# A decoder block on one core: three of sixteen heads' softmax levels turned by TensorE, queries turned by DMA in 64-row halves, and small steps of a tile moved

## The chip, the core and the metric

One core of a Trainium2 chip. The time is the device time of one execution of the whole program in microseconds; less is better. The kernel before took 596.62 us in the median of three runs (596.43 to 601.62). TensorE (PE) multiplies and turns, VectorE (DVE), ScalarE (ACT) and GpSimd (POOL) do the elementwise work, and SyncE (SP) issues the DMAs. Each engine works through its own list of instructions in order; semaphores join them.

## What is computed

`x` has 4 sequences of 256 tokens with 256 features, 1024 tokens in all. Three blocks follow each other, each behind a layer norm: causal self-attention, cross-attention against `ctx_2048`, and a feed-forward layer with ternary weights. The change lies in the cross-attention:

```
q = (x @ Wq + bq), 16 heads of 16 features, scaled;   k, v = cond @ Wkv + bkv
q, k, v rounded to 127 levels a row (v: a column)
attn = softmax(q k^T) over all 1024 keys of the batch
attn = round(attn / s) * s,  s = max(attn) / 255
x = x + (attn @ v) @ Wp + bp
```

## The kernel before, in words

The 1024 tokens are eight tiles of 128 rows. The self-attention runs over 64 units of two heads and fills the first half of the program; in its last units (a plan of numbered slots) the keys and values of the cross-attention and the queries of tile 0 are made. The feed-forward layer ends the program.

The cross-attention is one loop over `n` from 0 to 127: tile `t = n // 16`, head `h = n % 16`. Per head TensorE makes scores (L1651, two products of 512 keys) into one of three PSUM banks `ps_x`; VectorE takes the row maximum (`x_max`, L1205); GpSimd makes the bias (`x_bias`, L632); ScalarE takes the exponential (`x_exp`, L873), which writes 128 x 1024 levels of 16 bits, scaled so that they come out rounded. SP turns these levels with a DMA transpose (L502), and six steps later TensorE multiplies them with the values (`x_pv`, L1698, eight products of 16 columns into `ps_z`). `levels` has four buffers (`LV`), `levelsT` eight (`LT`). The scores of head n wait for the exponential of head n-3, since they share a bank.

Keys and queries are held as rounded numbers split so that bf16 holds them: 48 rows a head (`ST`, three parts of 16). Two neighbouring heads share 96 rows of keys; the queries of one of them stand in their 48 rows and the other 48 are zero. `q_round` (L1194) writes these into `q_cols`, TensorE turns them as steps `qs0` and `qs1` (L1560), eight transposes each, and ScalarE copies them to `q_rows` (L821).

Between the heads stand the small steps of a tile. For tile t: the normed x of tile t+1 is turned (`xT2`) and multiplied (`q`), z of tile t-1 is scaled by the sums (`z_out` on VectorE, `z_scale` on GpSimd), turned (`zT`) and multiplied with Wp (`y2`), added to x (`add_y2`); in tiles 3, 5 and 7 two finished tiles are normed and turned for the feed-forward layer (`x3`). All of them share one PSUM bank, `ps_m`, in the fixed order `misc`. `MISC` says at which head TensorE does which; `misc_free` makes a step wait until the step before it is read, and `misc_wait` makes the reader wait for the step. VectorE and ScalarE have their own order by `h`, behind the maximum or the exponential of that head: z_out at 6, add_y2 at 11, copy of zT at 8, copies of q_rows at 12 and 14, and `PREP` for the query's steps.

On TensorE the step n is: scores of n, P.V of n-6, then the small step of that head, if there is one.

Of the kernel before, what the change touches and what calls it, by code (L numbers as in the profile page):

```python
# [40 lines left out]
P = 128  # L41


def build(nc, ctx, x, ctx_2048, Wq, Wk, Wv, Wo, gq, gk, xWq, xbq, xWkv, xbkv, xWp, xbp, w1, w3, w2, out):
# [39 lines left out]
    ST = PARTS * XD  # L84
    FH = w1.shape[0]
# [35 lines left out]
    k_rows = q_parts[0:2 * ST, 0, :, :, :].rearrange("p c h s -> p (c h s)").bitcast(BF16).rearrange("p (h n) -> p h n", h=XH // 2)  # L121
# [8 lines left out]
    k_cols = sb("k_cols", [P, 2, XH, ST], BF16)  # L130
# [14 lines left out]
    q_cols = sb("q_cols", [P, XH // 2, 2, 2 * ST], BF16)  # L145
    q_rows = sb("q_rows", [2 * ST, 2, XH, P], BF16)
# [136 lines left out]
    q_rows_ready = sem("q_rows_ready")  # L283
# [4 lines left out]
    levels_ready = sem("levels_ready")  # L288
    levels_turned = [sem(f"levels_turned{i}") for i in range(LT)]
# [86 lines left out]
    slots[NU - 4].append(("qs0", 0))  # L376
    slots[NU - 3].append(("qs1", 0))
# [7 lines left out]
    def wait_full(eng, it):  # L385
# [5 lines left out]
               "kS": k_rows_ready, "W": w_turned_ready, "xT2": x2T_ready, "q": xq_ready, "qs0": q_rows_ready, "qs1": q_rows_ready}  # L391

    def wait_free(eng, it):

        if turn[it] >= NR:
            kind, n = order[turn[it] - NR]
            eng.wait_ge(read_by[kind], n + (2 if kind == "qs1" else 1))
# [7 lines left out]
    NX = T * XH  # L405
    def turned_wait(eng, n):

        eng.wait_ge(levels_turned[n % LT], 16 * (n // LT + 1))
# [8 lines left out]
    MISC = {1: "xT2", 3: "q", 8: "zT", 11: "y2", 12: "qs0", 14: "qs1"}  # L417

    def misc_at(t, h):

        if h == 6 and t in (3, 5, 7):
            return ("x3", (t - 3) // 2)
        if h not in MISC:
            return None
# [7 lines left out]
    mread = {"xT2": (x2T_ready, 1, 1), "q": (xq_ready, 1, 1), "qs0": (q_rows_ready, 2, 1), "qs1": (q_rows_ready, 2, 2), "zT": (zT_ready, 1, 1),  # L432
             "y2": (x2_ready, 1, 1), "x3": (x3_ready, 1, 1)}

    def misc_free(pe, it):
        if mturn[it]:
            k, t = misc[mturn[it] - 1]
            sm, per, off = mread[k]
            pe.wait_ge(sm, per * t + off)
# [30 lines left out]
    def _(sp):  # L470
# [26 lines left out]
        sp.dma_start(bkv_sb[:, :], xbkv.rearrange("(a n) -> a n", a=1).to_broadcast([P, 2 * D])).then_inc(lx["bkv"], 16)  # L497
        for n in range(NX):
            sp.wait_ge(levels_ready, n + 1)
# [9 lines left out]
    def _(pool):  # L509
# [22 lines left out]
        pool.memset(q_cols[:, :, :, :], 0.0).then_inc(q_zeroed, 1)  # L532

# [1241 lines left out]
```

## Time and profile before

| | |
|---|---|
| Median of three runs | 596.62 us (596.43, 596.62, 601.62) |
| Profiled execution, its own time | 601.28 us |
| Its span, first to last instruction | 598.8 us |
| TensorE busy | 467.6 us (78%), mean granted clock 0.826 |
| VectorE busy | 420.6 us (70%) |
| ScalarE busy | 408.5 us (68%) |
| GpSimd busy | 195.5 us (33%) |
| DMA transposes of levels | 128 |

A span is the time from the first to the last instruction; the profiled execution's own time is 2.5 us longer. The granted clock is given as a share of 2.4 GHz: 0.5 is 1.2 GHz, 1.0 is 2.4 GHz, and a value between is a mean over time at the two. Matmul records overlap and their ends are modelled, so a busy TensorE isn't one at its peak. A line such as `[3.28 <-DVE z L1314]` says that the engine was idle for 3.28 us before this instruction and that VectorE's instruction of line 1314, which writes z, ended the wait.

### The profile page before, as it was taken

How to read it: one execution, taken by the hardware profiler on the slowest of the kernel's cores; microseconds unless marked ns; L12 is line 12 of the kernel's file. 1: busy time of each engine (PE TensorE's matmuls, PEld its weight loads, DVE VectorE, ACT ScalarE, POOL GpSimd, SP SyncE). 2: the span in 40 equal slices, each digit the busy share in tenths (PEclk: the TensorE clock that was granted, in tenths of full speed). 3: DMA queues.
4: the chain of work that ended last, by engine and by line, in shares of the span. 5: the costliest groups of instructions: out<-in, count | busy, mean ns of one | idle time of the engine just before them, and what ended most of it. 6: DMA issues, size and time to landing. Idle time of an engine off the chain costs nothing.

```text
span 598.8 us, 12144 instructions
## 1 busy us (share of the span) xinstructions
PE 467.6 (78%) x4022; PEld 329.2 (55%) x4022; DVE 420.6 (70%) x808; ACT 408.5 (68%) x1116; POOL 195.5 (33%) x359
## 2 busy tenths in 40 slices
PE   3788998989899988878667766768776576665887
PEld 1556885889678966556434343434444343433445
DVE  5778858685768576795688786877687776775644
ACT  5698977587858764775259677776767586776432
POOL 2355544254425543453112131212121211221433
PEclk9999999999999988999775676765566666756889
DMA  8640000000000300000049777776777687878001
GB/s 277 198 142 2 2 2 2 2 2 2 2 1 2 124 2 2 1 2 1 0 70 178 137 132 137 141 133 105 151 128 140 120 125 133 144 141 147 1 18 53
DMA packets 145405, 46.39 MB, mean 77 GB/s; under 512 B 135916, under 2 KB 143168, under 8 KB 145344
## 3 DMA queue, kind: packets, MB, share of 16 engines
q1 hardware_dynamic: 145344, 45.63, 37.8%
q8 instruction: 32, 0.52, 0.4%
q14 instruction: 29, 0.24, 0.1%
HBM read 11.01 MB, written 1.05 MB: 20 GB/s over the span
## 4 chain that ended last, share of the span: by engine, by line
PE 35%; issue 31%; DVE 14%; POOL 9%; ACT 7%; DMA 2%; POOLq 0%; DVEq 0%; SPq 0%; ACTq 0%
PE big L1490 6%; PE big L1420 5%; POOL xbias L632 4%; PE bank L1533 4%; PE big L1726 3%; PE big L1651 3%; DVE xmax L1205 2%; PE big L1505 2%; PE big L1520 2%; PE bank L1420 2%; DVE pT_lo L1016 2%; PE bank L1742 2%; PE bank L1597 1%; ACT probs L758 1%; PE big L1477 1%
## 5 line engine op out<-in xcount | busy, mean ns | idle before, releaser
L873 ACT ACTIVATE stage<-big,xbias,xq_scale 128x1024 uint16<-128x1024 f32 x128 | 153.7, 1202 | 76.3 <-POOL xbias L632 75.0
L1205 DVE TENSOR_REDUCE xmax<-big 128x1 f32<-128x1024 f32 x128 | 152.8, 1219 | 60.1 <-PE big L1651 60.0
L1651 PE MATMUL big<-q_parts,q_rows 96*128 96x512 bf16 x256 | 118.1, 562 | 18.9 <-ACT q_rows L821 12.4
L1698 PEld LDWEIGHTS bank<-xnT_hi,stage 128*128 128x128 f16 x1024 | 53.7, 110 | 86.5 <-issue 75.7
L632 POOL TENSOR_SCALAR xbias<-xmax,xq_scale 128x1 f32<-128x1 f32 x128 | 36.8, 287 | 195.5 <-DVE xmax L1205 192.5
L561 POOL TENSOR_TENSOR probs<-probs,rsum 128x256 f32<-128x256 f32 (+1 forms) x64 | 53.0, 828 | 96.4 <-DVE rsum L1007 96.3
L1698 PE MATMUL bank<-xnT_hi,stage 128*128 128x16 bf16 x1024 | 49.7, 177 | 26.8 <-DVE z L1314 22.3
L758 ACT ACTIVATE probs<-big,ebias,rq 128x128 f32<-128x128 f32 (+1 forms) x128 | 64.7, 519 | 2.3 <-DVE ebias L999 2.1
L1505 PE MATMUL big<-kT_hi,q_parts 128*128 128x128 f16 (+1 forms) x256 | 46.1, 247 | 0.0
L778 ACT ACTIVATE oT_hi<-bank 128x256 f16<-128x256 f32 x64 | 25.1, 393 | 30.2 <-PE bank L1533 30.2
L1533 PE MATMUL bank<-pT_hi,v_hi 128*128 128x256 f16 x96 | 27.1, 282 | 23.3 <-DVE pT_lo L1016 23.1
L1651 PEld LDWEIGHTS big<-q_parts,q_rows 96*128 96x128 bf16 x256 | 23.3, 117 | 29.1 <-issue 17.9
L1016 DVE SCALAR_TENSOR_TENSOR pT_lo<-big,pT_hi 128x256 f16<-128x256 f32 (+1 forms) x64 | 35.3, 552 | 3.0 <-ACT pT_hi L770 2.5
L989 DVE TENSOR_REDUCE negmax<-big 128x2 f32<-128x256 f32 (+1 forms) x64 | 35.2, 550 | 1.6 <-PE big L1507 1.3
L1027 DVE SCALAR_TENSOR_TENSOR oT_lo<-bank,oT_hi 128x256 f16<-128x256 f32 x64 | 27.1, 423 | 8.7 <-ACT oT_hi L778 8.7
L529 POOL TENSOR_TENSOR rq<-q_ms,minus_half 128x4 f32<-128x4 f32 x32 | 32.3, 1009 | 2.7
L770 ACT ACTIVATE pT_hi<-big 128x256 f16<-128x256 f32 (+1 forms) x64 | 32.3, 504 | 1.1 <-PE big L1520 0.5
L1520 PE MATMUL big<-identF,probs 128*128 128x128 f32 x192 | 32.0, 276 | 0.0
L1505 PE MATMUL big<-kT_lo,q_parts 128*128 128x128 f16 (+1 forms) x128 | 31.6, 247 | 0.0
L1490 PE MATMUL big<-wo_hi,oT_hi 128*128 128x256 f16 x112 | 30.5, 273 | 0.0
L1490 PE MATMUL big<-wo_hi,oT_lo 128*128 128x256 f16 x112 | 30.5, 273 | 0.0
L1490 PE MATMUL big<-wo_lo,oT_hi 128*128 128x256 f16 x112 | 30.5, 273 | 0.0
(231 smaller groups left out, 1202.6 us busy)
## 6 DMA issues: line engine op xcount, KB each, us to landing
stage<-in_L_attn_Wq SPq DMA_DIRECT2D x4, 512.0 KB, 7.8
q_parts<-in_L_attn_Wo SPq DMA_DIRECT2D x1, 2048.0 KB, 15.7
stage<-stage SPq DMA_TRANSPOSE x128, 3.2
stage<-in_L_ffn_w SPq DMA_DIRECT2D x2, 640.0 KB
ctx_sb<-in_ctx SPq DMA_DIRECT2D x1, 1024.0 KB, 6.3
out<-x_sb SPq DMA_DIRECT2D x8, 128.0 KB, 1.7
x_sb<-in_x SPq DMA_DIRECT2D x1, 768.0 KB, 10.6
stage<-in_L_ffn_w SPq DMA_DIRECT2D x1, 682.0 KB, 6.3
```

The lines of the kernel that those rows point to most:

```text
L561: pool.tensor_tensor(p, p, rsum[:, s % 4, :].unsqueeze(2).to_broadcast([P, 2, K]), ALU.mult).then_inc(probs_ready, 1)
L632: pool.tensor_scalar(xbias[:, n % 4, :], xmax[:, n % 4, :], xq_scale[:, t % 2, h:h + 1], LN255, ALU.mult, ALU.add).then_inc(xbias_ready, 1)
L758: ins = act.activation(probs[:, s % 4, i, 0:K], ps_s[s % 3][:, i * K:(i + 1) * K], ACT.Exp, bias=ebias[:, s % 4, i:i + 1], scale=rq[:, b % ...
L873: act.activation(levels[:, n % LV, :], ps_x[n % NXB][:, :, :].rearrange("p a b -> p (a b)"), ACT.Exp, bias=xbias[:, n % 4, :], scale=xq_sc ...
L1016: dve.scalar_tensor_tensor(pT_lo[:, s % 2, 0:2 * K], ps_t[:, 0:2 * K], PS, pT_hi[:, s % 2, 0:2 * K], ALU.mult, ALU.subtract).then_inc(pT_r ...
L1205: dve.tensor_reduce(xmax[:, n % 4, :], ps_x[n % NXB][:, :, :].rearrange("p a b -> p (a b)"), AX.X, ALU.max, negate=True).then_inc(xmax_rea ...
L1490: ins = pe.matmul(ring_of(it)[:, 0:D], o[:, h, qt * P:(qt + 1) * P], w[:, h, :], start=(h == 0 and o is oT_hi and w is wo_hi), stop=(h == ...
L1505: pe.matmul(o, q_parts[:, b % 2, c, h, qt * P:(qt + 1) * P], k[:, b % 2, h // REP, 0:K], start=(c == 0 and k is kT_hi), stop=(c == 1))
L1520: ins = pe.transpose(ps_t[:, o:o + P], probs[:, s % 4, i, kb * P:(kb + 1) * P], identF[:, :])
L1533: ins = pe.matmul(ps_o[:, 0:2 * P], v[:, b % 2, kb, kvh * HD:(kvh + 1) * HD], p[:, s % 2, kb * 2 * P:(kb + 1) * 2 * P], start=(kb == 0 and ...
L1651: ins = pe.matmul(ps_x[n % NXB][:, c, :], q_rows[:, t % 2, h, :], k_rows[:, h // 2, c * 512:(c + 1) * 512], start=True, stop=True)
L1698: ins = pe.matmul(ps_z[:, h * XD:(h + 1) * XD], levelsT[:, n % LT, k, :].bitcast(F16), v_levels[:, k, h * XD:(h + 1) * XD], start=(k == 0) ...
```

## The change

Heads 2, 7 and 12 of each tile (`PE_TURNED`) are turned by TensorE, eight bf16 transposes into `ps_m` three steps later (`TLAG`, the new step `tr`), and copied into `levelsT` by VectorE (2, 12) or ScalarE (7); SP leaves them out. A head's part has 64 rows (`HR`, 48 used, the rest zero); `q_cols` of a tile is 128 x 1024 and one DMA transpose (`q_turn`) writes both halves of all pairs into `q_rows`, with two heads in rows 0 to 63 and 64 to 127. The scores of a head use its 64 rows. `qs0`, `qs1` and `q_rows_copy` go. `q` moves from head 3 to 4, `zT` from 8 to 9, `y2` from 11 to 12, `x3` from 6 to 13; VectorE's steps move with them; `z_out` stands ahead of the maximum of head 6; P.V of a tile's head 0 waits one step and is done with that of head 1. Lines with only `...` mark what is left out, and the table that tells who reads which bank in the slots of the self-attention is left out too.

```diff
@@ -82,6 +82,7 @@
...
+    HR = P // 2
@@ -118,7 +119,7 @@
...
-    k_rows = q_parts[0:2 * ST, 0, :, :, :].rearrange("p c h s -> p (c h s)").bitcast(BF16).rearrange("p (h n) -> p h n", h=XH // 2)
+    k_rows = q_parts[:, 0, :, :, :].rearrange("p c h s -> p (c h s)").bitcast(BF16).rearrange("p (h n) -> p h n", h=XH // 2)
@@ -127,7 +128,7 @@
...
-    k_cols = sb("k_cols", [P, 2, XH, ST], BF16)
+    k_cols = sb("k_cols", [P, 2, XH, HR], BF16)
@@ -142,8 +143,8 @@
...
-    q_cols = sb("q_cols", [P, XH // 2, 2, 2 * ST], BF16)
-    q_rows = sb("q_rows", [2 * ST, 2, XH, P], BF16)
+    q_cols = sb("q_cols", [P, XH // 2, 2, HR], BF16)
+    q_rows = sb("q_rows", [P, 2, XH // 2, P], BF16)
@@ -280,12 +281,13 @@
...
-    q_rows_ready = sem("q_rows_ready")
+    q_rows_turned = [sem(f"q_rows_turned{i}") for i in range(2)]
...
+    levelsT_copied = sem("levelsT_copied")
@@ -373,8 +375,6 @@
...
-    slots[NU - 4].append(("qs0", 0))
-    slots[NU - 3].append(("qs1", 0))
@@ -403,9 +403,27 @@
...
+    PE_TURNED = {2: "dve", 7: "act", 12: "dve"}
+    turned_by_pe = [n for n in range(NX) if n % XH in PE_TURNED]
+    copy_no = {n: i for i, n in enumerate(turned_by_pe)}
...
     def turned_wait(eng, n):
-        eng.wait_ge(levels_turned[n % LT], 16 * (n // LT + 1))
+        if n in copy_no:
+            eng.wait_ge(levelsT_copied, copy_no[n] + 1)
+        else:
+            eng.wait_ge(levels_turned[n % LT], 16 * sum(m not in copy_no for m in range(n % LT, n + 1, LT)))
...
+    def levels_free_wait(eng, n):
...
+        if n in copy_no:
+            misc_wait(eng, ("tr", n))
+        else:
+            turned_wait(eng, n)
...
+    def q_rows_wait(eng, t):
...
+        eng.wait_ge(q_rows_turned[t % 2], 16 * (t // 2 + 1))
@@ -414,12 +432,15 @@
...
-    MISC = {1: "xT2", 3: "q", 8: "zT", 11: "y2", 12: "qs0", 14: "qs1"}
+    MISC = {1: "xT2", 4: "q", 9: "zT", 12: "y2"}
+    TLAG = 3
     def misc_at(t, h):
-        if h == 6 and t in (3, 5, 7):
+        if h == 13 and t in (3, 5, 7):
...
+        if h - TLAG in PE_TURNED:
+            return ("tr", XH * t + h - TLAG)
@@ -429,14 +450,16 @@
...
-    mread = {"xT2": (x2T_ready, 1, 1), "q": (xq_ready, 1, 1), "qs0": (q_rows_ready, 2, 1), "qs1": (q_rows_ready, 2, 2), "zT": (zT_ready, 1, 1),
-             "y2": (x2_ready, 1, 1), "x3": (x3_ready, 1, 1)}
+    mread = {"xT2": x2T_ready, "q": xq_ready, "zT": zT_ready,
+             "y2": x2_ready, "x3": x3_ready}
     def misc_free(pe, it):
...
-            sm, per, off = mread[k]
-            pe.wait_ge(sm, per * t + off)
+            if k == "tr":
+                pe.wait_ge(levelsT_copied, copy_no[t] + 1)
+            else:
+                pe.wait_ge(mread[k], t + 1)
@@ -495,7 +518,20 @@
...
+        def q_turn(t):
...
+            sp.wait_ge(q_levels_ready, t + 1)
+            if t >= 2:
+                sp.wait_ge(xscores_ready, XH * (t - 1))
+            sp.dma_start_transpose(q_rows[:, t % 2, :, :], q_cols[:, :, :, :].rearrange("p h e r -> p (h e r)")).then_inc(q_rows_turned[t % 2], 16)
...
+        q_turn(0)
...
+            if n % XH == 12 and n // XH + 1 < T:
+                q_turn(n // XH + 1)
+            if n in copy_no:
+                continue
@@ -530,6 +566,7 @@
...
+        pool.memset(k_cols[:, :, :, :], 0.0).then_inc(q_zeroed, 1)
@@ -584,7 +621,7 @@
         def k_last(t):
...
-            pool.tensor_tensor(k_cols[:, t % 2, :, 2 * XD:3 * XD], heads(k_work[:, t % 2, :]), k_cols[:, t % 2, :, XD:2 * XD],
+            pool.tensor_tensor(k_cols[:, t % 2, :, 2 * XD:ST], heads(k_work[:, t % 2, :]), k_cols[:, t % 2, :, XD:2 * XD],
@@ -792,13 +829,14 @@
...
-                           ring_of(("kS", t))[0:2 * ST, :].bitcast(BF16).rearrange("p (h n) -> p h n", h=XH // 2),
+                           ring_of(("kS", t))[:, :].bitcast(BF16).rearrange("p (h n) -> p h n", h=XH // 2),
...
         def k_part(t, c):
...
+                act.wait_ge(q_zeroed, 2)
@@ -813,21 +851,11 @@
...
-        def q_rows_copy(t, half):
...
-            misc_wait(act, (f"qs{half}", t))
-            if t >= 2:
-                act.wait_ge(xscores_ready, XH * (t - 1))
-            act.activation(q_rows[:, t % 2, half * 8:half * 8 + 8, :],
-                           ps_of((f"qs{half}", t))[0:2 * ST, :].bitcast(BF16).rearrange("p (h n) -> p h n", h=8), ACT.Copy).then_inc(q_rows_ready, 1)
...
         def item(it):
...
-            if it[0] in ("qs0", "qs1"):
-                q_rows_copy(it[1], int(it[0][2]))
@@ -867,13 +895,20 @@
...
-                turned_wait(act, n - LV)
+                levels_free_wait(act, n - LV)
...
+        def levelsT_copy(n):
...
+            misc_wait(act, ("tr", n))
+            if n >= LT:
+                act.wait_ge(xpv_done, n - LT + 1)
+            act.activation(levelsT[:, n % LT, :, :], ps_m.bitcast(U16).rearrange("p (k q) -> p k q", k=T), ACT.Copy).then_inc(levelsT_copied, 1)
@@ -885,12 +920,12 @@
...
-            if h == 6 and t in (3, 5, 7):
+            if PE_TURNED.get(h - TLAG) == "act":
+                levelsT_copy(n - TLAG)
+            if h == 13 and t in (3, 5, 7):
...
-            if h == 8 and t:
+            if h == 9 and t:
...
-            if h in (12, 14) and t + 1 < T:
-                q_rows_copy(t + 1, (h - 12) // 2)
@@ -1188,12 +1223,12 @@
...
-                misc_wait(dve, ("qs1", t - 1))
+                q_rows_wait(dve, t - 1)
...
-                dve.wait_ge(q_zeroed, 1)
+                dve.wait_ge(q_zeroed, 2)
...
-                dst = q_cols[:, :, e, e * ST:(e + 1) * ST].rearrange("p h (c d) -> p h c d", c=PARTS)
+                dst = q_cols[:, :, e, 0:ST].rearrange("p h (c d) -> p h c d", c=PARTS)
@@ -1300,6 +1335,13 @@
...
+        def levelsT_copy(n):
...
+            misc_wait(dve, ("tr", n))
+            if n >= LT:
+                dve.wait_ge(xpv_done, n - LT + 1)
+            dve.tensor_copy(levelsT[:, n % LT, :, :], ps_m.bitcast(U16).rearrange("p (k q) -> p k q", k=T)).then_inc(levelsT_copied, 1)
@@ -1348,15 +1390,17 @@
...
-        PREP = {0: (ln2_c,), 5: (q_bias, q_amax), 6: (q_scales,), 8: (q_div,), 10: (q_round,)}
+        PREP = {0: (ln2_c,), 4: (q_bias, q_amax), 6: (q_scales,), 8: (q_div,), 9: (q_round,)}
...
+            if h == 6 and t:
+                z_out(t - 1)
...
+            if PE_TURNED.get(h - TLAG) == "dve":
+                levelsT_copy(n - TLAG)
...
-            if h == 6 and t:
-                z_out(t - 1)
@@ -1365,12 +1409,12 @@
...
-                if h == 8:
+                if h == 14:
...
-            if h == 11 and t:
+            if h == 12 and t:
@@ -1552,12 +1596,11 @@
...
-            elif k_ in ("qs0", "qs1"):
-                pe.wait_ge(q_levels_ready, t + 1)
-                h0 = 8 * int(k_[2])
-                dst = ps[0:2 * ST, :].bitcast(BF16)
-                for h in range(8):
-                    ins = pe.transpose(dst[:, h * P:(h + 1) * P], q_cols[:, (h0 + h) // 2, h % 2, :], identB[:, :])
+            elif k_ == "tr":
+                pe.wait_ge(levels_ready, t + 1)
+                dst = ps.bitcast(BF16)
+                for k in range(T):
+                    ins = pe.transpose(dst[:, k * P:(k + 1) * P], levels[:, t % LV, k * P:(k + 1) * P].bitcast(BF16), identB[:, :])
@@ -1602,7 +1645,7 @@
...
-            dst = ring_of(it)[0:2 * ST, :].bitcast(BF16)
+            dst = ring_of(it)[:, :].bitcast(BF16)
@@ -1639,20 +1682,20 @@
...
-                    pe.wait_ge(read_by[kind], k + (2 if kind == "qs1" else 1))
+                    pe.wait_ge(read_by[kind], k + 1)
...
-                pe.wait_ge(q_rows_ready, 2 * (t + 1))
+                q_rows_wait(pe, t)
...
+            hr = slice(h % 2 * HR, (h % 2 + 1) * HR)
...
-                ins = pe.matmul(ps_x[n % NXB][:, c, :], q_rows[:, t % 2, h, :], k_rows[:, h // 2, c * 512:(c + 1) * 512], start=True, stop=True)
+                ins = pe.matmul(ps_x[n % NXB][:, c, :], q_rows[hr, t % 2, h // 2, :], k_rows[hr, h // 2, c * 512:(c + 1) * 512], start=True, stop=True)
...
-        side_items = {"cT": ctx_turned, "kv": ctx_kv, "kS": keys_turned, "W": ffn_weights, "xT2": x_misc, "q": x_misc,
-                      "qs0": x_misc, "qs1": x_misc}
+        side_items = {"cT": ctx_turned, "kv": ctx_kv, "kS": keys_turned, "W": ffn_weights, "xT2": x_misc, "q": x_misc}
@@ -1703,7 +1746,9 @@
...
-            if n >= XLAG:
+            if n >= XLAG and (n - XLAG) % XH:
+                if (n - XLAG) % XH == 1:
+                    x_pv(n - XLAG - 1)
```

## Rows read from the trace of the kernel before

**Rows 1.** Stretches: us; busy PE, PEld, DVE, ACT, POOL (count); PEclk; DMA share, GB/s.

```profile
362.71:393.48 30.77, 21.37 (x189) 12.46 (x189) 22.62 (x31) 22.53 (x36) 6.62 (x19) 0.67 0.73 137
...
458.11:491.75 33.64, 23.72 (x193) 14.01 (x193) 24.93 (x39) 23.33 (x38) 7.32 (x20) 0.60 0.73 124
...
sum 246.41, PE 173.84 PEld 99.89 DVE 181.47 ACT 179.66 POOL 52.82; mean PE 21.73 PEld 12.49 DVE 22.68 ACT 22.46 POOL 6.60
```

**Rows 2.** Timeline of VectorE, tile 2: start, us, instruction, [idle before it, ended by].

```profile
368.68 2.36 DVE L1205 TENSOR_REDUCE xmax<-big 128x1 f32<-128x1024 f32 x2 [1.97 <-PE big L1651]
...
374.75 2.36 DVE L1205 TENSOR_REDUCE xmax<-big 128x1 f32<-128x1024 f32 x2 [1.09 <-PE big L1651]
...
388.47 1.22 DVE L1205 TENSOR_REDUCE xmax<-big 128x1 f32<-128x1024 f32 x1 [0.72 <-PE big L1651]
391.77 1.23 DVE L1205 TENSOR_REDUCE xmax<-big 128x1 f32<-128x1024 f32 x1 [2.07 <-PE big L1651]
```

**Rows 3.** Timeline of TensorE in the same tile.

```profile
365.74 2.04 PE L1554 MATMUL bank<-xwq_sb,xnT_lo 128*128 128x256 f32 x4 [0.27 <-ACT xnT_lo L814]
...
373.43 0.36 PE L1698 MATMUL bank<-xnT_hi,stage 128*128 128x16 bf16 x8 [3.28 <-DVE z L1314]
...
377.28 0.66 PE L1570 MATMUL bank<-identF,z_v 128*128 128x128 f32 x2 [1.36 <-POOL z_v L640]
...
383.52 0.65 PE L1560 MATMUL bank<-identB,q_cols 128*96 128x128 bf16 x8
384.01 0.60 PE L1651 MATMUL big<-q_parts,q_rows 96*128 96x512 bf16 x2
...
387.35 0.65 PE L1560 MATMUL bank<-identB,q_cols 128*96 128x128 bf16 x8 [1.93 <-ACT q_rows L821]
...
390.72 1.01 PE L1651 MATMUL big<-q_parts,q_rows 96*128 96x512 bf16 x2 [2.10 <-ACT q_rows L821]
391.52 0.40 PE L1698 MATMUL bank<-xnT_hi,stage 128*128 128x16 bf16 x8
391.78 1.01 PE L1651 MATMUL big<-q_parts,q_rows 96*128 96x512 bf16 x2
```

**Rows 4.** Waits of TensorE, 303.9 to 550.3 us: total us, times, longest.

```profile
PE bank L1698 <- DVE z L1314: 22.3, 7, 3.9
...
PE big L1651 <- ACT q_rows L821: 12.4, 7, 2.1
```

**Rows 5.** Groups by line and shape: count | busy us, mean ns | idle before, releaser.

```profile
L873 ACT ACTIVATE stage<-big,xbias,xq_scale 128x1024 uint16<-128x1024 f32 x128 | 153.7, 1202 | 76.3 <-POOL xbias L632 75.0
L1205 DVE TENSOR_REDUCE xmax<-big 128x1 f32<-128x1024 f32 x127 | 151.7, 1219 | 60.1 <-PE big L1651 60.0
...
L632 POOL TENSOR_SCALAR xbias<-xmax,xq_scale 128x1 f32<-128x1 f32 x127 | 36.5, 288 | 188.1 <-DVE xmax L1205 185.1 <-ACT stage L873 1.4
L873 ACT ACTIVATION_READ_ACCUMULATOR stage<-big,xbias,xq_scale 128x1 f32 x128 | 24.7, 193 | 0.0
...
L821 ACT ACTIVATE q_rows<-bank 96x1024 bf16<-96x1024 bf16 x14 | 14.1, 1009 | 0.0
...
L863 ACT ACTIVATE zT<-bank 128x256 f32<-128x256 f32 x7 | 2.6, 377 | 0.0
...
L1140 DVE COPY w2T<-big 128x1024 bf16<-128x1024 bf16 x1 | 0.7, 681 | 0.0
```

**Rows 6.** The transposes' line, whole trace: ns on SP's queue min/median/max; landing.

```profile
L502 SPq DMA_TRANSPOSE stage<-stage x128: 1231/1252/2501, 305.2 to 550.5; - x128
...
DMA to landing us min/median/max: 3.0/3.2/4.9
```

**Rows 7.** Timeline of all engines near the program's start.

```profile
3.05 1.38 POOL L532 MEMSET q_cols<- 128x1536 bf16 x1
...
5.59 0.73 DVE L944 TENSOR_SCALAR xn<-x_sb,mv,rstd 128x256 f32<-128x256 f32 x2 [1.12 <-POOL rstd L529]
...
8.63 0.58 ACT L684 ACTIVATE xnT_hi<-big 128x512 f16<-128x512 f32 x1
```

More of the change, by code:

```diff
@@ L390, in build @@
     read_by = {"xT": xnT_ready, "K": kn_ready, "V": v_ready, "Q": q_ready, "R": q_squares_ready, "kT": kT_ready, "Y": x1_ready, "cT": ctxT_ready, "kv": kv_ready,
-               "kS": k_rows_ready, "W": w_turned_ready, "xT2": x2T_ready, "q": xq_ready, "qs0": q_rows_ready, "qs1": q_rows_ready}
+               "kS": k_rows_ready, "W": w_turned_ready, "xT2": x2T_ready, "q": xq_ready}
     def wait_free(eng, it):
@@ L396, in wait_free @@
             kind, n = order[turn[it] - NR]
-            eng.wait_ge(read_by[kind], n + (2 if kind == "qs1" else 1))
+            eng.wait_ge(read_by[kind], n + 1)
     def unit(s):
```

## The prediction

> **What bounds the kernel now.** I read the times per stretch first, then VectorE's and TensorE's work in order of time inside one stretch, then the waits and the durations.
>
> The change lies in the cross-attention: eight row tiles of 16 heads, 246.4 us of the span from the first softmax on. Cut at the first softmax of each tile [rows 1], an ordinary tile lasts 30.8 us and no engine fills it: VectorE is busy 22.6, ScalarE 22.5, TensorE 21.4 us, the DMA engines 73%. A tile with an x3 step (tiles 3 and 5) lasts 33.6. So it is an order in which engines wait for each other. A head passes scores, maximum, bias, softmax; the scores of head n need the bank that softmax n-3 frees. By rows this ring takes 1.20 + 0.19 (softmax and its sum), 1.01 (scores), 1.22 (maximum), 0.29 (bias) and some 0.3 of hops, so about 4.0 us for three heads, 1.35 a head [rows 3, 5]; sixteen would be 21.6.
>
> What lies between 21.6 and 30.8 is seen in VectorE's gaps: 1.97, 1.09, 0.72 and 2.07 us are the ones of one tile that matter here, each ended by scores that came late [rows 2]; all idle time of that tile is 30.77 - 22.62 = 8.2 [rows 1]. TensorE's rows name the causes [rows 3]: the query projection, 2.04 us between the scores of heads 3 and 4; 3.28 us in which P.V of a tile's head 0 waits for z, which VectorE makes behind the maximum of head 6; 1.93 and 2.10 us behind ScalarE's two copies of q_rows. Over the stretch the z wait is 22.3 us and the one of scores behind q_rows 12.4, seven times each [rows 4].
>
> TensorE's granted clock is 0.67 in an ordinary tile: a third of it at 2.4 GHz, the rest at 1.2 [rows 1]. It stands at the lower level behind the long waits (scores 1.01 us at 390.7) and at the higher behind unbroken work (0.60 at 384.0) [rows 3].
>
> **The parts.** The removed waits first. z now comes ahead of the maximum of head 6, and P.V of head 0 one step later, so the 3.28 goes; its share in VectorE's gaps is the 1.09 [rows 2]. The moved z waits for P.V of head 15, a step (5) that TensorE has done before scores 6, so the maximum of head 6, queued behind it, pays only z's own work; GpSimd's scaling, still behind bias 7, is ready two steps ahead of zT at 9, and the 1.36 of L1570 [rows 3] goes too. The turning of q_cols on TensorE, sixteen transposes a tile, goes, and with it the waits of 1.93 and 2.10 (VectorE: 0.72 and 2.07) and two copies of 1.01 us on ScalarE [rows 2, 3, 5].
>
> Added on VectorE: two copies of turned levels a tile, PSUM to SBUF, 128x1024 of 2 bytes. The same shape took 0.68 us [rows 5], so 1.36. For data of 16 bits in uint16 instead of bf16 no row stands; VectorE's pass over 1024 columns of four bytes took 1.22 [rows 5], which would make it 2.4: the bounds are 1.36 and 2.4 and I take the like shape. ScalarE gets one such copy, 1.01 for the two removed: a gain off the path.
>
> Added on TensorE: 24 transposes a tile, three groups of eight; eight cost 0.65 us at the high clock [rows 3], about 1.0 at the low; against two such groups removed, half to one us more, off VectorE's path except in (a). SP keeps 13 transposes of levels and one of q_cols a tile instead of 16, at 1.25 us each on its queue and 3.2 to landing [rows 6]: less, and nobody waited for it much. I count nothing for that.
>
> Moved, with new waits. One PSUM bank serves all small TensorE steps in order, and each waits until the one before is read. I follow a tile by the rows' durations.
> (a) z's transpose moves from step 8 to 9, and the turning of head 7 stands at step 10, one step behind, where the next step was three behind before. Its bank is read by ScalarE's copy of zT (0.38), queued behind the softmax of head 9 (1.20) [rows 5]. So TensorE, with the scores of heads 11, 12 queued behind, stands until about 1.7 us after that softmax starts, turns (0.65 to 1.0) and only then makes scores 11 (0.60 to 1.01). VectorE has one maximum and the rounding of the queries (0.6) to do meanwhile: idle 2.25 us at the low clock, 1.4 at the high.
> (b) The output projection (the query projection's shape, 2.04 low, about half high) now stands between the scores of heads 12 and 13, and VectorE adds its result at step 12: idle 1.2 low, 0.3 high.
> (c) The turned queries come by DMA: issued behind head 11's transpose, 1.25 + 3.2 = 4.45 us after softmax 11 [rows 6]; the next tile's scores could start two heads (about 3.6) after it, but TensorE must first turn head 12. I take 0.3; bounds 0 and 2.2 (the longest landing, 4.9, less what covers it).
> (d) The query projection moves to step 4 and VectorE's bias add, formerly two heads later, to the same step: it waits behind the maximum, idle 0.75 low, 0 high.
> (e) Hops as now, 0.6.
> VectorE's idle time is thus 5.1 us a tile at the low clock and 2.6 at the high one; with a third of the time high as now, 4.3. An ordinary tile: 22.6 + 1.36 + 4.3 = 28.3, 2.5 less.
>
> x3 tiles: x3's step moves to 13, so the turning of head 12 (step 15) waits for x3's two reads behind softmax 13 and maximum 14; I put 1.0 on it. By 24.9 + 1.4 + 4.6 + 1.0 = 31.9 they lose 1.7. The first tile has no z: 2.8 of q_rows gaps against 1.36 and 0.3, so 1.1 less. The last tile, where (a) and the copies stand against the z wait, 0.
>
> Outside the stretch: GpSimd's clearing grows from 1536 to 3072 columns, 1.38 us more ahead of the first rstd [rows 7]. VectorE's x norm, 0.73 us behind that rstd, then ends near 7.7 instead of 6.3; the copy of x that it feeds starts only at 8.63 now, behind ScalarE's weight copies [rows 7], so most of it is covered. k_rows has 128 rows for 96 in the same copy. The two turnings of tile 0's queries leave TensorE and ScalarE ahead of the stretch, beside the self-attention. I take 0 for all, bounds -2 and +1.
>
> Sum: 4 x 2.5 + 2 x 1.7 + 1.1 = 14.5 us. The profiled execution took 601.3 us (span 598.8) against a median of 596.6; the difference carries over to the median: **582 us**. All at the low clock the tile is 29.1, and 1.7 x 4 + 1.2 x 2 + 1 gives 586.5.
>
> **The rivals.**
> *The clock rises.* With the 2 to 3 us waits gone TensorE is seldom at rest long, and unbroken work is what preceded the high level in these rows. At 2.4 GHz throughout a tile is 22.6 + 1.36 + 2.6 = 26.6 and the sum 4.2 x 6 + 3 = 28: 568. Against it: (a) leaves a wait of some 2 us in each tile, the size after which the clock stands low at 390.7.
> *The waits only change place.* If (a) and (c) are at their upper ends (zT's copy behind a late softmax, queries at 4.9), VectorE's idle falls from 8.2 to about 6.6 and its copies eat the rest: 595. For it: the one bank and the fixed order remain. Against: the z wait, the largest, has no successor.
> *Slower: changing the shape of the array.* Scores go from 96 rows to 64-row halves, between P.V groups over 128 rows, two changes a head. Today such neighbours overlap: scores 390.72 + 1.01 run to 391.73 while P.V starts at 391.52, and P.V runs to 391.92 while scores start at 391.78 [rows 3]. If each change empties the array, these 0.21 and 0.14 are lost, 0.35 a head, 5.6 a tile. TensorE's own work at 1.2 GHz is 16 x 1.06 (scores and P.V) + 2 x 2.04 (projections) + 2 x 0.66 (x2T, zT) + 3 x 0.95 (levels) = 25.2; with the 2.0 of (a) 27.2, with 5.6 it is 32.8, and TensorE becomes the bound: 2.0 us more in six tiles, 12 in all, 609. It decides from (30.8 - 27.2) / 16 = 0.22 us a head. No row shows a 64-row product, so the other end is 0, which I take, since 96 beside 128 rows overlap today. The Trainium skill, "TensorEngine Tiling (Array Packing)", Key Properties, says that changing the tiling mode drains TensorE; by that rule this rival would come true in full if the drain is as long as the overlaps.
>
> **How the numbers follow.** About 1% (6 us) is what a measurement here can tell from no change. Forecast 0.50 (own range 572 to 590); clock 0.12; waits change place 0.22; drain 0.14; 0.02 left. Faster by over 1% (below 590.6): 0.49 + 0.12 + 0.04 = 0.65. Within: 0.01 + 0.16 + 0.03 = 0.20. Slower: 0.15, the drain and a poor end of the second rival. The range goes from the clock rival, 567, to 599, and leaves out the drain and the edges.
>
> **What would show it.** TensorE's waits for z and for q_rows' copies are gone. A new wait of about 2 us for ScalarE's zT copy stands before the turning transposes once a tile (seven times). VectorE's busy time in the stretch is about 11 us higher and its idle time half. Tiles of 28 to 29 us; copies of 0.68 and 1.01. The scores' matmul keeps 0.6 to 1.01 a pair and overlaps P.V; if starts of scores and P.V move apart by 0.2, it is the drain. The forecast fails if the granted clock leaves 0.6 to 0.75, or if scores of head 0 wait over 1 us for the queries' DMA.

## The result, and the profile after

The changed kernel took 595.57 us (median of 12 runs, 593.42 to 599.95) against 600.64 for the kernel before in 12 runs, among them the three shown above: a ratio of 0.993, interval 0.990 to 0.996. It is 4 us faster by the ratio and 5 by the medians, where 14.5 were forecast, and inside the 1% that the prediction called no change. The profiled execution took 596.11 us, its span is 594.3.

Three views answer to the rows of before. First the stretches; the columns are those of [rows 1], and the lines are the tile that answers to the one at 362.71, the x3 tile, and all eight tiles in one.

```profile
361.65:391.83 30.18, 27.35 (x197) 11.39 (x197) 24.00 (x33) 21.90 (x35) 6.62 (x19) 0.50 0.71 121
454.24:486.50 32.26, 28.41 (x201) 12.10 (x201) 26.48 (x41) 22.42 (x36) 7.31 (x20) 0.50 0.65 122
...
304.35:545.70 241.35, 213.65 (x1542) 89.49 (x1543) 193.58 (x264) 175.69 (x282) 52.55 (x151) 0.51 0.67 120
```

The stretch is 5.1 us shorter than the 246.41 of [rows 1]. Two columns changed far more than that: TensorE is busy 213.65 us instead of 173.84, and its granted clock is 0.51 where the two tiles shown of before had 0.67 and 0.60. In the ordinary tile TensorE now works 27.35 of 30.18 us at a clock of 0.50, so at 1.2 GHz throughout. The last tile, for which the prediction counted no change, takes 29.15 us where it took 28.00.

Next the waits of TensorE from 300 to 548 us, as in [rows 4].

```profile
PE bank L1603 <- ACT zT L891: 10.6, 7, 1.6
PE big L1695 <- ACT stage L901: 7.8, 13, 1.2
...
PE bank L1741 <- DVE z L1356: 3.1, 6, 0.9
...
PE big L1695 <- DMA q_rows<-q_cols: 1.4, 1, 1.4
PE bank L1603 <- DVE x3lo L1390: 1.2, 3, 0.4
```

Of the 22.3 us for z 3.1 are left, and the 12.4 for ScalarE's q_rows copies are gone. The new wait for zT's copy ahead of the turning stands there seven times, 1.5 us each.

Third, TensorE in order of time in the tile of 361.65, to be held beside [rows 3]. Scores are L1695, P.V is L1741, the turning L1603.

```profile
363.51 1.03 PE L1695 MATMUL big<-q_parts,q_rows 64*128 64x512 bf16 x2
364.47 0.38 PE L1741 MATMUL bank<-xnT_hi,stage 128*128 128x16 bf16 x8
364.79 1.03 PE L1695 MATMUL big<-q_parts,q_rows 64*128 64x512 bf16 x2
...
371.40 0.57 PE L1741 MATMUL bank<-xnT_hi,stage 128*128 128x16 bf16 x16 [0.24 <-DVE z L1356]
...
378.88 1.03 PE L1603 MATMUL bank<-identB,stage 128*128 128x128 bf16 x8 [1.57 <-ACT zT L891]
379.84 1.03 PE L1695 MATMUL big<-q_parts,q_rows 64*128 64x512 bf16 x2
```

From scores to scores it is 364.79 - 363.51 = 1.28 us; in [rows 3] it was 391.78 - 390.72 = 1.06 at the same clock level. Scores to P.V went from 0.80 to 0.96, P.V to scores from 0.26 to 0.32. Each matmul lasts as long as before; they only start further apart. That is 0.22 us a head and 3.5 a tile.

Last, VectorE's gaps in that tile, against [rows 2].

```profile
363.30 1.23 DVE L1240 TENSOR_REDUCE xmax<-big 128x1 f32<-128x1024 f32 x1 [0.68 <-PE big L1695]
...
368.08 0.42 DVE L1203 TENSOR_TENSOR xnT_lo<-bank,bq_sb 128x256 f32<-128x256 f32 x1 [1.00 <-PE bank L1598]
...
380.91 2.50 DVE L1240 TENSOR_REDUCE xmax<-big 128x1 f32<-128x1024 f32 x2 [2.60 <-PE big L1695]
384.41 0.42 DVE L1363 TENSOR_TENSOR x_sb<-bank,x_sb 128x256 f32<-128x256 f32 x1 [1.00 <-PE bank L1618]
385.38 1.23 DVE L1240 TENSOR_REDUCE xmax<-big 128x1 f32<-128x1024 f32 x1 [0.54 <-PE big L1695]
```

All of them end with work of TensorE that came late. VectorE idles 30.18 - 24.00 = 6.2 us in this tile, against 8.2 before. The prediction had it at half.

### The profile page after: what moved, and what is told of

Same layout as the page of the kernel before. It is cut to its first block, busy times and chain, and to the rows that moved or that the text cites. A ratio compares the mean times of both kernels' runs of the same rounds, so it can differ in the third digit from the quotient of the medians.

```text
span 594.3 us, 12269 instructions
## 1 busy us (share of the span) xinstructions
PE 506.9 (85%) x4086; PEld 317.4 (53%) x4086; DVE 432.0 (73%) x824; ACT 403.3 (68%) x1108; POOL 196.3 (33%) x360
## 4 chain that ended last, share of the span: by engine, by line
PE 38%; issue 28%; DVE 13%; POOL 10%; ACT 8%; DMA 2%; POOLq 0%; DVEq 0%; ACTq 0%; SPq 0%
PE big L1534 5%; PE big L1464 5%; POOL xbias L669 4%; PE bank L1577 4%; PE big L1771 4%; PE big L1695 3%; PE big L1564 2%; PE big L1549 2%; PE bank L1464 2%; DMA stage<-stage 2%; ACT stage L901 2%; DVE xmax L1240 2%; PE bank L1618 2%; DVE pT_lo L1051 2%; PE bank L1787 1%
## 5 line engine op out<-in xcount | busy, mean ns | idle before, releaser
L1240 DVE TENSOR_REDUCE xmax<-big 128x1 f32<-128x1024 f32 x128 | 154.4, 1219 | 34.6 <-PE big L1695 32.9
L1695 PE MATMUL big<-q_parts,q_rows 64*128 64x512 bf16 x256 | 122.1, 610 | 9.5 <-ACT stage L901 7.8
L1741 PEld LDWEIGHTS bank<-xnT_hi,stage 128*128 128x128 f16 x1024 | 36.9, 106 | 102.6 <-issue 96.2
L1741 PE MATMUL bank<-xnT_hi,stage 128*128 128x16 bf16 x1024 | 47.4, 176 | 7.5 <-DMA stage<-stage 3.9
L1603 PE MATMUL bank<-identB,stage 128*128 128x128 bf16 x192 | 24.6, 309 | 11.8 <-ACT zT L891 10.6
L1695 PEld LDWEIGHTS big<-q_parts,q_rows 64*128 64x128 bf16 x256 | 15.3, 106 | 33.7 <-ACT stage L901 23.3
L1534 PE MATMUL big<-wo_lo,oT_hi 128*128 128x256 f16 x112 | 30.7, 274 | 0.0
```

What stands on the lines that cost most here:

```text
L1240: dve.tensor_reduce(xmax[:, n % 4, :], ps_x[n % NXB][:, :, :].rearrange("p a b -> p (a b)"), AX.X, ALU.max, negate=True).then_inc(xmax_rea ...
L1534: ins = pe.matmul(ring_of(it)[:, 0:D], o[:, h, qt * P:(qt + 1) * P], w[:, h, :], start=(h == 0 and o is oT_hi and w is wo_hi), stop=(h == ...
L1695: ins = pe.matmul(ps_x[n % NXB][:, c, :], q_rows[hr, t % 2, h // 2, :], k_rows[hr, h // 2, c * 512:(c + 1) * 512], start=True, stop=True)
L1741: ins = pe.matmul(ps_z[:, h * XD:(h + 1) * XD], levelsT[:, n % LT, k, :].bitcast(F16), v_levels[:, k, h * XD:(h + 1) * XD], start=(k == 0) ...
```

## The experiments

Three theories were put against each other. The first (theory A of the expectations): the gain is lost to the 64-row scores between P.V groups of 128 rows, by the drains (time lost where neighbouring products differ in rows) and by the clock that stays low. The second: it is lost to the three heads turned by TensorE, through the wait for zT's copy or through TensorE's own work. The third: taking the z wait out is worth less than was counted. A time is the median of the kernel named, a ratio is to the kernel before on the same chip, where that took 599.2 to 600.8 us.

**Scores over all rows.** In the changed kernel each score multiplies all 128 rows; the neighbour head's products are added in, so the scores are those of two heads' sum. Nothing else changes.

```diff
-            hr = slice(h % 2 * HR, (h % 2 + 1) * HR)
+            hr = slice(0, P)
```

> The changed kernel with the scores over all 128 rows: each head's scores hold its neighbour's sum too, nothing else differs. Theory A (the 64-row product costs: the array is emptied at each change between 64 and 128 rows, and the clock stays at 1.2 GHz): steps of scores and P.V at the low clock go from 1.28 back to 1.06 us, the granted clock of the stretch rises from 0.50 to 0.6 or more, an ordinary tile from 30.2 to 27 to 28.5 us, the whole 12 to 25 us less than the changed kernel. Theory B (the waits only changed place, above all the one for zT's copy): steps may shrink, but tiles stay within 0.5 us of 30.2 and the whole within 5 us.

578.79 us, 0.966 (0.962 to 0.969): 16.8 us faster than the change, and 3 below the forecast. Stretches and TensorE's timeline of this kernel:

```profile
304.85:532.00 227.15, 161.81 (x1541) 96.46 (x1542) 189.88 (x263) 174.03 (x281) 52.53 (x151) 0.74 0.72 128
```

```profile
332.22 1.06 PE L1695 MATMUL big<-q_parts,q_rows 128*128 128x512 bf16 x2
333.07 0.41 PE L1741 MATMUL bank<-xnT_hi,stage 128*128 128x16 bf16 x8
333.33 1.01 PE L1695 MATMUL big<-q_parts,q_rows 128*128 128x512 bf16 x2
```

The clock is 0.74 instead of 0.51, the steps are close again (0.85 and 0.26; later, at the high clock, a head takes 0.64). In the kernel before it is 0.63 at the high clock, from 384.01 in [rows 3] to this line:

```profile
384.64 0.59 PE L1651 MATMUL big<-q_parts,q_rows 96*128 96x512 bf16 x2
```

So the 64-row scores cost 16.8 us, more than the gain that is missing.

**The same shape in the kernel before.** A head has 48 rows of queries there, filled with zeros to 96. Only the first 64 are multiplied: for the first head of a pair they hold all three parts, for the second only one part of three, so its scores are coarser.

```diff
-... q_rows[:, t % 2, h, :], k_rows[:, h // 2, c * 512:(c + 1) * 512], ...
+... q_rows[0:64, t % 2, h, :], k_rows[0:64, h // 2, c * 512:(c + 1) * 512], ...
```

> The kernel before with scores over the first 64 of its 96 rows, the rest of the products left out. Theory A: steps 1.06 to 1.28 at the low clock, the clock of the stretch falls from 0.63 to about 0.5, and the whole grows by 8 to 20 us. Theory B: the long waits of the kernel before cover it; within 3 us of the kernel before.

611.91 us, 1.021 (1.018 to 1.025): 12.7 us slower by this alone. The tile that answers to the one at 362.71:

```profile
361.20:394.37 33.17, 27.70 (x189) 11.17 (x189) 22.99 (x31) 22.93 (x36) 6.63 (x19) 0.50 0.69 127
```

The same two marks as in the changed kernel: clock 0.50 for 0.67, TensorE busy 27.70 for 21.37.

**Drain or clock.** Two kernels part them. In one, P.V of the changed kernel too runs over 64 rows (half of each tile's keys are left out of P.V), so that neighbours have one shape again. In the other, the scores have 128 rows as above and P.V 64, so that the shapes still change but the long products fill the array (its scores are again of two heads' sum, and half of the keys are left out of P.V).

```diff
+            hr = slice(0, HR)
...
-... levelsT[:, n % LT, k, :].bitcast(F16), v_levels[:, k, ...
+... levelsT[hr, n % LT, k, :].bitcast(F16), v_levels[hr, k, ...
```

> The changed kernel with P.V too over 64 rows (half of the keys left out of that product), so scores and P.V have one shape and only the small steps change it. It parts the two halves of theory A. If emptying the array is what costs: steps of about 1.06 and 8 to 15 us less, whatever the clock. If the clock is what costs and few rows hold it down: steps shorter but the clock stays at 0.50, and the gain stays below 8 us. Theory B: within 5 us.

> The changed kernel with scores over 128 rows (two heads' sums) and P.V over 64 (half of its keys left out): as many changes of shape as in the changed kernel, but the long products use all rows. It parts what emptying the array costs from what the clock costs. If few rows in the long products hold the clock down: granted clock 0.65 to 0.75 in the stretch, steps of about 0.75 at the high clock and 1.28 at the low, the whole between the 579 us of full rows and the 596 of the change, nearer to 579. If the changes of shape themselves hold the clock down: clock 0.50 to 0.56, steps 1.28, the whole 590 to 597 us.

586.07 us, 0.979 (0.975 to 0.983), for 64 and 64 rows; 584.76 us, 0.975 (0.972 to 0.979), for 128 and 64. The stretch of the first, then that of the second:

```profile
304.77:536.50 231.73, 177.72 (x1540) 89.61 (x1540) 190.84 (x264) 173.89 (x282) 52.55 (x151) 0.56 0.70 125
```

```profile
304.58:538.70 234.12, 180.43 (x1540) 89.63 (x1540) 191.85 (x264) 174.74 (x282) 52.54 (x151) 0.73 0.70 124
```

And TensorE's timeline of the second, at 1.2 GHz and later at 2.4:

```profile
332.74 1.04 PE L1695 MATMUL big<-q_parts,q_rows 128*128 128x512 bf16 x2
333.71 0.38 PE L1741 MATMUL bank<-xnT_hi,stage 64*128 64x16 bf16 x8
334.02 1.04 PE L1695 MATMUL big<-q_parts,q_rows 128*128 128x512 bf16 x2
...
354.50 0.60 PE L1695 MATMUL big<-q_parts,q_rows 128*128 128x512 bf16 x2
...
355.32 0.60 PE L1695 MATMUL big<-q_parts,q_rows 128*128 128x512 bf16 x2
```

With changing shapes a head takes 1.28 us at the low clock and 0.82 at the high one, whichever of the two products is the short one; with 128 rows in both, 1.06 and 0.64. So the change of shape costs some 0.2 us a head at either clock. That the array is emptied is a name for it: the rows show only that the starts move apart.

The clock goes with the rows of the scores: 0.51 and 0.56 with 64, 0.73 and 0.74 with 128, whatever P.V has. The share of the stretch in which TensorE is busy doesn't order them: 89% at 0.51 (213.65 of 241.35 us), 77% both at 0.56 (177.72 of 231.73) and at 0.73 (180.43 of 234.12), 71% at 0.74 (161.81 of 227.15). The four times make a table:

| P.V rows | scores 64 rows | scores 128 rows |
|---|---|---|
| 128 | 595.57 (shapes change) | 578.79 |
| 64 | 586.07 | 584.76 (shapes change) |

Three of them part the two losses. From 595.57 to 584.76 the shapes change in both kernels and the steps are the same; the rows of the scores and the clock (0.51 and 0.73) differ: 10.8 us. From 584.76 to 578.79 the clock stays (0.73 and 0.74) and the changes of shape go: 6.0 us. The intervals leave each of these uncertain by some 3 us.

The fourth kernel, with 64 and 64 rows, is no clean measure of the drain, since it gains in another way too. Every second head's scores lie in rows 64 to 127 and P.V in rows 0 to 63, and TensorE runs the two at the same time:

```profile
362.40 0.60 PE L1695 MATMUL big<-q_parts,q_rows 64*128 64x512 bf16 x1
362.42 0.44 PE L1742 MATMUL bank<-xnT_hi,stage 64*128 64x16 bf16 x11
```

P.V starts 0.02 us behind these scores, and not some 0.8 us as behind those of 128 rows. So the 9.5 us between 595.57 and 586.07 hold both the drain and this overlap, and the 8 to 15 us of the expectation came in part for a reason that it didn't have. Both parts of the first theory hold; by the clean pairs the clock looks the larger, which the noise leaves open.

**The place of one turning.** Head 4 is turned by TensorE in place of head 7, away from zT's copy.

```diff
-PE_TURNED = {2: "dve", 7: "act", 12: "dve"}
+PE_TURNED = {2: "dve", 4: "act", 12: "dve"}
```

> The changed kernel with heads 2, 4 and 12 turned by TensorE instead of 2, 7 and 12: no turning stands behind zT's copy. Theory B: the wait of 1.6 us for zT's copy is gone, VectorE's gap of 2.6 us with it, tiles of 28 to 28.8 us, the whole 10 to 18 us less. Theory A: TensorE is the bound at 1.28 us a step; the wait goes but its time comes back as later scores elsewhere, the whole 0 to 8 us less.

586.82 us, 0.980 (0.976 to 0.984): 8.8 us faster than the change. TensorE's waits in this kernel:

```profile
PE bank L1613 <- ACT stage L910: 8.4, 7, 1.6
PE bank L1593 <- DVE xnT_lo L1196: 2.7, 4, 2.2
PE bank L1741 <- DVE z L1356: 2.7, 6, 0.9
PE big L1695 <- DMA q_rows<-q_cols: 2.2, 2, 1.5
```

The wait for zT has gone, but z's transpose (L1613) now waits 8.4 us for ScalarE's copy of the turned head: the one bank hands the wait on to the next step. The gain lies between the ranges of the two theories. The stretch:

```profile
304.35:537.60 233.25, 213.08 (x1541) 89.43 (x1542) 194.28 (x264) 174.81 (x282) 52.55 (x151) 0.51 0.71 124
```

TensorE is as busy as in the changed kernel (213.08 and 213.65 us) at the same clock of 0.51, and the stretch is 8.1 us shorter, so the gain is order, neither clock nor work.

**No turning by TensorE.** All 16 heads go through the DMA queue as before; the rest of the change stays.

```diff
-PE_TURNED = {2: "dve", 7: "act", 12: "dve"}
+PE_TURNED = {}
```

> The changed kernel with no head turned by TensorE: all 16 levels a tile and the queries go by DMA, 17 transposes a tile. One part of the change undone. By the theory that TensorE's steps, VectorE's two copies and the wait for zT's copy lengthen a tile at the low clock: 8 to 14 us less than the change, 582 to 588. By the rival that the DMA queue (17 x 1.46 us = 24.8 a tile) is the next bound: ScalarE waits for turned levels, within 4 us of the change.

573.25 us, 0.956 (0.952 to 0.960): 22 us faster than the change. Its stretch:

```profile
301.84:521.80 219.96, 191.57 (x1356) 72.10 (x1356) 183.70 (x248) 167.68 (x274) 53.20 (x151) 0.53 0.92 161
```

and ScalarE's waits in it:

```profile
ACT stage L901 <- POOL xbias L669: 57.3, 63, 8.6
ACT stage L901 <- DMA stage<-stage: 2.8, 6, 1.1
```

and two of TensorE's:

```profile
PE big L1695 <- DMA q_rows<-q_cols: 7.6, 5, 3.1
...
PE bank L1741 <- DMA stage<-stage: 2.4, 2, 1.6
```

At nearly the same clock (0.53 and 0.51) TensorE is busy 22.1 us less (213.65 - 191.57) and the stretch is 21.4 us shorter (241.35 - 219.96). That the two numbers agree doesn't show that TensorE's work alone set the time, since the place of one head gave 8.1 us with all of that work left in. The DMA engines, with all sixteen heads and the queries, are 0.92 busy; softmax waits 2.8 us for turned heads in the whole stretch, TensorE 2.4 for them and 7.6 for the queries. So the rival of the expectation, the DMA queue as the next bound, falls: what the full queue costs is far less than what three heads on TensorE cost. (The 1.46 us that the expectation gives a transpose is an estimate: 0.76 of 246.41 us, shared by 128.)

**z's order alone.** In the kernel before, z ahead of the maximum of head 6 and P.V of head 0 one step later.

```diff
+            if h == 6 and t:
+                z_out(t - 1)
             if n >= 2:
                 x_max(n)
...
-            if h == 6 and t:
-                z_out(t - 1)
...
-            if n >= XLAG:
+            if n >= XLAG and (n - XLAG) % XH:
+                if (n - XLAG) % XH == 1:
+                    x_pv(n - XLAG - 1)
```

> The kernel before with one part of the change alone: z ahead of the maximum of head 6 and P.V of a tile's head 0 one step later. If TensorE's wait for z (22.3 us, seven times) lies on the path as VectorE's gap of 1.1 us behind it says: 6 to 10 us less than before, the wait below 4 us. If another wait takes its place at once: within 3 us.

589.59 us, 0.982 (0.978 to 0.987): 9.9 us, so the third theory falls; the prediction had counted the 1.09 of [rows 2] in seven tiles, 7.6 us. TensorE's waits, here and then in the kernel before:

```profile
PE bank L1560 <- ACT q_rows L821: 12.8, 7, 2.0
PE big L1651 <- ACT q_rows L821: 12.4, 7, 2.4
...
PE bank L1570 <- POOL z_v L640: 8.6, 4, 2.2
```

```profile
PE bank L1560 <- ACT q_rows L821: 12.6, 7, 2.0
...
PE bank L1570 <- POOL z_v L640: 5.4, 4, 1.4
```

The z wait is gone and q_rows' two waits stand as before; the wait for GpSimd's scaling of z has grown from 5.4 to 8.6 us.

**A version without the two faults.** The queries of a head lie in 128 rows, 64 of them zero, so each score is that of its own head alone and the array is full; their transposes become two a tile, issued at head 10 (first kernel). Then head 4 is turned in place of 7 (second); then the two transposes are issued apart, at heads 10 and 14, each with its own semaphore (third); then no head (fourth) or head 12 alone (fifth) is turned by TensorE. Of the third kernel's edits the diff shows four places.

```diff
-    q_cols = sb("q_cols", [P, XH // 2, 2, HR], BF16)
-    q_rows = sb("q_rows", [P, 2, XH // 2, P], BF16)
+    q_cols = sb("q_cols", [P, XH // 2, 2, P], BF16)
+    q_rows = sb("q_rows", [P, 2, XH, P], BF16)
...
-                dst = q_cols[:, :, e, 0:ST]...
+                dst = q_cols[:, :, e, e * HR:e * HR + ST]...
...
-            if n % XH == 12 and n // XH + 1 < T:
+            if n % XH in (10, 14) and n // XH + 1 < T:
...
-                ins = pe.matmul(..., q_rows[hr, t % 2, h // 2, :], k_rows[hr, h // 2, ...
+                ins = pe.matmul(..., q_rows[:, t % 2, h, :], k_rows[:, h // 2, ...
```

> The change with full rows that compute what is wanted: a head's queries over 128 rows, its neighbour's 64 zero, turned by two DMA transposes a tile that SP issues two heads earlier. Theory A: as the run with 128 rows, 576 to 582 us against about 599 before, clock 0.70 to 0.75, and TensorE's wait for the queries' DMA (9.5 us there) below 5. Theory B, or a second DMA that comes too late: 588 or more.

> The same with heads 2, 4 and 12 turned by TensorE. If the clock and the wait for zT's copy are two separate losses: another 5 to 10 us, 568 to 575. If at the higher clock VectorE is the bound (23.5 us busy a tile) and the wait is covered: within 3 us of the version with heads 2, 7 and 12.

> Full rows with heads 2, 4, 12 by TensorE, and the two DMA transposes of the queries parted: the first half behind head 9, the second behind head 13, each with its own semaphore. If ScalarE's 17.4 us of waits for turned levels come from the two transposes in a row on SP's queue: those waits below 6 us and 3 to 8 us less than the 573 of the unparted ones. If they come from the number of transposes: no change within 2 us.

> The same as the parted version with no head turned by TensorE: 18 DMA transposes a tile, 26.3 us at 1.46 each. If TensorE's turning is worth having once the clock is up because it takes DMA transposes off a queue that is nearly full: 6 to 15 us more than the parted version with three heads, ScalarE waits for DMA over 30 us. If it is not: the same within 3 us or less.

> The parted version with one head (12) turned by TensorE and copied by ScalarE: between none and three. If ScalarE's waits for DMA with none (15.3 us) are a cost that one transpose less relieves: 2 to 5 us less than none. If each turned head costs its TensorE time on the path, as three against none did (5.5 us for three): 1 to 3 us more than none.

| kernel | us | ratio (interval) | clock, span | softmax waits for DMA, us |
|---|---|---|---|---|
| full rows | 577.93 | 0.965 (0.960 to 0.971) | 0.892 | 4.6 |
| and head 4 | 573.02 | 0.955 (0.952 to 0.959) | 0.895 | 17.4 |
| and apart | 569.10 | 0.949 (0.945 to 0.952) | 0.889 | 10.7 |
| none turned | 563.59 | 0.939 (0.934 to 0.944) | 0.863 | 15.3 |
| one turned | 565.15 | 0.944 (0.940 to 0.949) | 0.888 | 10.3 |

Clock and waits are those of the profiled execution, which for the first kernel took 583.97 us. The fourth, 32 us below the change, is the best that was run; it and the fifth can't be told apart. Two expectations missed. Issuing the transposes apart was to bring the wait for DMA below 6 us and left 10.7, though the time fell by the 3 to 8 us that were expected with it. With no head turned the kernel was to be 6 to 15 us slower than the third, for want of room on the DMA queue, or within 3 us of it; it is 5.5 faster. At 1.04 of the 16 engines' time (as far as that column can be taken) softmax's wait grew only from 10.7 to 15.3 us, and TensorE's for turned heads from 3.0 to 6.4. The stretches of the third and the fourth:

```profile
305.10:519.40 214.30, 153.10 (x1514) 93.29 (x1542) 190.58 (x264) 172.68 (x282) 52.90 (x151) 0.77 0.82 144
305.59:514.80 209.21, 152.18 (x1332) 83.40 (x1356) 181.55 (x247) 166.57 (x274) 53.15 (x151) 0.70 1.04 178
```

TensorE is busy about as long in both, with less to do at a lower clock (0.70 for 0.77); VectorE is busy 9.0 us less without its copies.

## Why the prediction was wrong

**Right.** The q_rows waits went, and of the z wait all but 3.1 us. VectorE's busy time in the stretch rose by 193.58 - 181.47 = 12.1 us, about 11 forecast, and the copies have the durations taken from the like shapes in [rows 5]. By line and shape, count | busy us, mean ns:

```profile
L1343 DVE COPY stage<-bank 128x1024 uint16<-128x1024 uint16 x16 | 11.0, 687 | 0.0
L910 ACT ACTIVATE stage<-bank 128x1024 uint16<-128x1024 uint16 x8 | 8.2, 1020 | 0.0
```

Step (a), the turning of head 7 behind zT's copy, came where it was said: 1.57 us on TensorE and 2.60 idle on VectorE for 2.25 at the low clock. (b), the output projection, is 1.00 + 0.54 for 1.2; (d), the query projection, 1.00 for 0.75; (c), the queries' DMA, 1.4 us once in the stretch, where TensorE is late anyway; with 128-row scores TensorE waits 9.5 us for it in six waits, over the 1 us each at which the prediction says that it fails. Start-up cost nothing, as counted: GpSimd's clearing takes 0.95 + 1.80 us now, ScalarE's copy of x starts at 8.86 instead of the 8.63 of [rows 7], and the first projection at 10.52 instead of 10.64.

**The step that failed: "with a third of the time high as now".** The tile's idle time was set between 5.1 us (low clock) and 2.6 (high) by the share of before, and gave 4.3. The clock then left the 0.6 to 0.75 that the forecast needed: 0.50. By the prediction's own working that is 0.8 us a tile and 582 becomes 586.5. I had tied the level to long waits and unbroken work, and [rows 3] hold a line against that: behind the wait of 1.93 us the eight transposes at 387.35 still took 0.65, the time at the high clock. The kernels with 64- and 128-row scores show that the rows of the long product count; by the clean pair this was 10.8 us, against the 4.5 of that working. The Trainium skill, "TensorE: Matmul & The Clock Gate", Part 1, says that the gate follows how busy TensorE has been recently; by busy time alone the kernel busy for 89% of its stretch would not stand lower (0.51) than the one busy for 71% (0.74), so here the measurement decides.

**The term taken as nothing: the change of shape.** For it the bounds 0 and 0.35 us a head stood, and I took 0, since 96 beside 128 rows overlap. Measured: 0.22, and 6.0 us of the whole by the clean pair. The rule of the Trainium skill, "TensorEngine Tiling (Array Packing)", Key Properties, that a change of tiling mode drains TensorE agrees with starts that move apart; the loss is smaller than the overlaps of 0.35, of which by the modelled ends some 0.13 are left (scores run to 364.54 where P.V starts at 364.47, P.V to 364.85 where scores start at 364.79). The rival "changing the shape of the array" was thus right in its mechanism, and sat at just the 0.22 from which it decides. Its tile with this price is 27.2 + 3.5 = 30.7 us, nearer to the measured 30.18 than the forecast's 28.3. It reckoned TensorE at 1.2 GHz throughout and gave no reason for that; the reason, that 64-row scores keep the clock there, was in no part of the prediction. Without 64-row scores the change measures 578.79, three below the forecast, and its ordinary tiles take 27.90 to 28.72 us against the 28.3 of the sum. The shortest:

```profile
360.51:388.41 27.90, 20.75 (x197) 12.41 (x197) 23.54 (x33) 21.67 (x35) 6.61 (x19) 0.74 0.68 123
```

So the sum over VectorE's gaps comes out at a clock and steps like those that it assumed. In part that is luck: the queries' DMA there costs more than (c) had, and the x3 tiles take 29.5 us for 31.9. One reading before the sum is off: the ring's terms add up to 4.2 us for three heads and not 4.0, which nothing in the forecast uses.

**"Half to one us more, off VectorE's path except in (a)".** The transposes' price was right (1.03 us for eight, 24 groups in the stretch), "off VectorE's path" was not. At 1.2 GHz TensorE works 27.35 of 30.18 us and has little room for more. Of the 21.4 us by which the stretch is shorter without the turning, 8.1 are the place of one head. The other 13.3 come with 21.5 us less work on TensorE and 10.6 less on VectorE (from the kernel with head 4 to the one with none); the runs don't part these two. With 128-row scores less of it shows (569.10 to 563.59, 5.5 us).

**The other rivals.** "The waits only change place" gave the time, 595, and that it did is largely luck: it needed (a) and (c) at their upper ends and VectorE idle 6.6 us. The idle time is 6.2, but (c) is nearly nothing, and with 128-row scores TensorE's wait for zT stands as before (12.4 us in all) while the time falls by 17 us. Its mechanism is there in part: the one bank hands waits on, and moving one head gave 8.8 us. "The clock rises" went the other way. That the DMA queue bounds was not a rival of mine; softmax waited 2.8 us for it at 0.92 of the engines' time and 15.3 at 1.04, and the kernels with the fuller queue were the faster ones.

## What to carry to other kernels

Before packing a product into fewer rows, look whether its neighbours have the same shape and which clock the stretch runs at: the saved rows bought TensorE no time here and took the clock. Work that goes to an engine with idle time should be priced against its busy share at the lower clock, since there the idle time may not exist. And when a queue is relieved, first look who waited for it; with all heads and the queries on the queue softmax waited 2.8 us.

## What was not expected of the hardware

The granted clock of the stretch went with the rows of the scores and not with TensorE's busy share: 0.51 and 0.56 with 64 rows (busy 89% and 77%), 0.73 and 0.74 with 128 (77% and 71%). Rows filled with zeros count as rows: with each head's queries padded to 128 rows the clock over the span was 0.89, with 64 rows 0.78. Products of 64 and 128 rows one behind the other start 0.22 us a head further apart at 1.2 GHz (1.28 for 1.06) and 0.18 at 2.4 GHz (0.82 for 0.64). Two products of 64 rows in different halves of the rows ran at the same time, 0.02 us from start to start.

Seventeen transposes of 128x1024 a tile left the DMA engines 0.92 busy and softmax waiting 2.8 us in 220. The Trainium skill, "VectorE: DVE Perf Modes", Rules for kernel authors, advises TensorE for a 128x128 transpose where PSUM will do as its destination, and DMA otherwise. Here the levels have to leave PSUM, by copies of 0.69 or 1.02 us, so by that rule the turning belongs to the DMA; the trace agrees, and without TensorE's turning the kernel was 22 us faster.
